# Three-bank activations with a second fc2 bank in the head, and the running sum of y moved behind the next scan

## What was changed

The head's eight results of fc1 per pair are made in three steps of three, three and two banks, which take turns between the first three banks of `ps_q` and of `ps_p`; one activation covers a whole step (1536, 1536, 1024 columns). fc2 has two banks of its own, `Q_BANK[3]` and `P_BANK[3]`, by the parity of the pair. It works a pair behind: its first half stands between the next pair's second and third fc1 step, its second half behind the third. A step of fc1 waits only for the activation two steps back. In the scan stage GpSimd's addition of a half waits, besides for its `hc`, for the end of the next half's scan.

```diff
--- before.py
+++ after.py
@@ -623,50 +623,61 @@
 
         HEAD_LOADS = 3 * (QUADS + 1)
 
+        FILLS = ((0, 3), (3, 3), (6, 2))
+        FC1_BANKS, FC2_BANK = (Q_BANK, P_BANK), (Q_BANK[3], P_BANK[3])
+
+        def fc1_step(q, p, n):
+            return 6 * q + 3 * p + n
+
         def load_head(sp, q, p):
 
             if first(q):
                 sp.wait_ge(s["pe_e"], pe_step(LAST - 1, QUADS, 3))
             else:
-                sp.wait_ge(s["pe_f"], 4 * q + 2 * p - 2)
+                sp.wait_ge(s["pe_f"], fc1_step(q - 1, p, 2) + 1)
             sp.wait_ge(s[f"xt_store{p}"], 16 * (QUADS * LAST + q + 1))
             sp.dma_start(xt_b[p], xt_dram[:, 2 * q + p, :]).then_inc(s[f"xb_load{p}"], 16)
 
-        def pe_fc1(pe, q, p, dh):
-
-            banks = (Q_BANK, P_BANK)[dh]
-            reached(pe, "f_act", 16 * q + 8 * p + 4 * dh - 4)
-            if dh == 0:
+        def pe_fc1(pe, q, p, n):
+
+            reached(pe, "f_act", fc1_step(q, p, n) - 1)
+            if n == 0:
                 pe.wait_ge(s[f"xb_load{p}"], 16 * (HEAD_LOADS + q + 1))
-            else:
-                reached(pe, "h_evac", 2 * q + p)
             settle(pe)
-            for a in range(4):
+            at, fills = FILLS[n]
+            for f in range(at, at + fills):
+                dh, a = f // 4, f % 4
                 for x in range(2):
                     c = 512 * (2 * dh + x)
-                    last = mm(pe, banks[a][64 * x:64 * x + 64, :], fc1[32 * a:32 * a + 32, :],
-                              xt_b[p][32 * a:32 * a + 32, c:c + 512], start=True, stop=True)
+                    last = mm(pe, FC1_BANKS[(3 * p + n) % 2][f - at][64 * x:64 * x + 64, :],
+                              fc1[32 * a:32 * a + 32, :], xt_b[p][32 * a:32 * a + 32, c:c + 512],
+                              start=True, stop=True)
             last.then_inc(s["pe_f"], 1)
 
-        def pe_fc2(pe, q, p):
-
-            pe.wait_ge(s["f_act"], 16 * q + 8 * p + 8)
+        def pe_fc2(pe, q, p, dh):
+
+            pe.wait_ge(s["f_act"], fc1_step(q, p, 2) + 1)
+            if dh == 0:
+                reached(pe, "h_evac", 2 * q + p - 1)
             settle(pe)
-            for u in range(8):
+            for u in range(4 * dh, 4 * dh + 4):
                 for g in range(4):
-                    last = mm(pe, P_BANK[3][32 * g:32 * g + 32, 0:128], fc2[:, 32 * u:32 * u + 32],
+                    last = mm(pe, FC2_BANK[p][32 * g:32 * g + 32, 0:128], fc2[:, 32 * u:32 * u + 32],
                               g_fc[p][:, 512 * u + 128 * g:512 * u + 128 * g + 128], start=(u == 0), stop=(u == 7))
-            last.then_inc(s["pe_h"], 1)
+            if dh:
+                last.then_inc(s["pe_h"], 1)
 
         def pe_head_round(pe, q):
 
-            pe_fc1(pe, q, 0, 0)
-            if not first(q):
-                pe_fc2(pe, q - 1, 1)
-            pe_fc1(pe, q, 0, 1)
-            pe_fc1(pe, q, 1, 0)
-            pe_fc2(pe, q, 0)
-            pe_fc1(pe, q, 1, 1)
+            for p in range(2):
+                pe_fc1(pe, q, p, 0)
+                pe_fc1(pe, q, p, 1)
+                behind = (q, 0) if p else (None if first(q) else (q - 1, 1))
+                if behind:
+                    pe_fc2(pe, *behind, 0)
+                pe_fc1(pe, q, p, 2)
+                if behind:
+                    pe_fc2(pe, *behind, 1)
 
         def pe_head(pe):
 
@@ -676,18 +687,18 @@
             pe_head_round(pe, 0)
             with pe.Fori(1, QUADS) as q:
                 pe_head_round(pe, q)
-            pe_fc2(pe, QUADS - 1, 1)
+            for dh in range(2):
+                pe_fc2(pe, QUADS - 1, 1, dh)
 
         def act_fc1(act, q):
 
-            for n in range(4):
-                p, dh = n // 2, n % 2
-                act.wait_ge(s["pe_f"], 4 * q + n + 1)
-                if dh == 0:
-                    reached(act, "pe_h", 2 * q + p - 1)
-                for a in range(4):
-                    c = 512 * (4 * dh + a)
-                    nc.scalar.activation(g_fc[p][:, c:c + 512], (Q_BANK, P_BANK)[dh][a], ACT.Gelu,
+            for p in range(2):
+                for n, (at, fills) in enumerate(FILLS):
+                    act.wait_ge(s["pe_f"], fc1_step(q, p, n) + 1)
+                    if n == 0:
+                        reached(act, "pe_h", 2 * q + p - 1)
+                    src = (ps_q, ps_p)[(3 * p + n) % 2]
+                    nc.scalar.activation(g_fc[p][:, 512 * at:512 * (at + fills)], src[:, 0:512 * fills], ACT.Gelu,
                                          bias=fc1_b[:, 0:1]).then_inc(s["f_act"], 1)
 
         def dve_head_out(dve, q, p):
@@ -695,7 +706,7 @@
             dve.wait_ge(s["pe_h"], 2 * q + p + 1)
             at = 128 * (2 * q + p)
             dst = h_t[:, at:at + 128] if isinstance(at, int) else h_t[:, bass.ds(at, 128)]
-            nc.vector.tensor_scalar(dst, P_BANK[3][:, 0:128], h_bias[:, 0:1], None, ALU.add).then_inc(s["h_evac"], 1)
+            nc.vector.tensor_scalar(dst, FC2_BANK[p][:, 0:128], h_bias[:, 0:1], None, ALU.add).then_inc(s["h_evac"], 1)
 
         def view(buf, at, n=HALF):
             return buf[:, at:at + n]
@@ -1140,12 +1151,19 @@
                 nc.gpsimd.tensor_tensor(v_t[:, r], v_t[:, r], l_t[:, r], ALU.add).then_inc(s["sum_ready"], 1)
             pool.wait_ge(s["y_start"], 1)
             nc.gpsimd.memset(marks[:, 1:2], 0.0).then_inc(s["y_added"], 1)
-            with pool.Fori(0, NSTATE) as n:
+
+
+            def add_to_y(n, h, scans):
+                r = slice(1024 * h, 1024 * h + 1024)
+                pool.wait_ge(s["unit_done"], 2 * n + h + 2)
+                pool.wait_ge(s["scan_done"], scans)
+                pool.wait_ge(s["y_added"], 2 * n + h + 1)
+                nc.gpsimd.tensor_tensor(y_t[:, r], y_t[:, r], hc[:, r], ALU.add).then_inc(s["y_added"], 1)
+            with pool.Fori(0, NSTATE - 1) as n:
                 for h in range(2):
-                    r = slice(1024 * h, 1024 * h + 1024)
-                    pool.wait_ge(s["unit_done"], 2 * n + h + 2)
-                    pool.wait_ge(s["y_added"], 2 * n + h + 1)
-                    nc.gpsimd.tensor_tensor(y_t[:, r], y_t[:, r], hc[:, r], ALU.add).then_inc(s["y_added"], 1)
+                    add_to_y(n, h, 2 * n + h + 2)
+            for h in range(2):
+                add_to_y(NSTATE - 1, h, 2 * NSTATE)
 
 
         def tail_store(sp):
```

## The program it belongs to

```python
def tok(coords, ...):                      # 64 images of 64x64 pixels, 3 channels in
    x = coords @ fc0_w + fc0_b             # 32 channels
    for sw, cw, cb in four_layers:
        x = gelu(spectral_conv(x, sw) + einsum('bchw,oc->bohw', x, cw) + cb)
    x = gelu(x @ fc1_w + fc1_b)            # 32 -> 64 channels: the head's fc1
    return x @ fc2_w + fc2_b               # 64 -> 1: the head's fc2

def attn(x, ...):                          # 16 states, a scan along each row of 64 pixels
    ...
    def step(h, inp):
        h = exp(dt * A) * h + (dt * u) * b_t
        y_t = sum(h * c_t, axis=-1)        # over the 16 states
    ...
    return (y + xc * D_skip) * silu(z) @ W_out.T + b_out

h = layernorm(tok(x) + attn(tok(x)))
h = layernorm(h + ffn(h))                  # 8 experts, the gate's best one counts
```

## Baseline

| what | us |
|---|---|
| median of 3 runs | 2073.12 (2072.54 to 2073.96) |
| profiled execution, its own time | 2079.28 |
| profiled execution, its span | 2077.3 |
| head, from the first fc1 to the first matmul of the tail | 1501.03 to 1710.83 |
| from one pair's fc1 into `ps_p` to the next pair's (1568.44 to 1574.83) | 6.39 |
| 1 MB load of a pair from DRAM, from issue to landing (median) | 5.0 |
| activation of 1024 columns out of PSUM (the tail's L1061, mean) | 1.11 |
| activation of 512 columns out of `ps_p` (L690, median) | 0.687 |
| scan on VectorE, mean of 32 | 3.39 |
| addition to `y_t` on GpSimd, median of 32 | 2.36 |

### Profiler output for the unedited kernel

The page is one execution under the profiler, slowest core; times in us unless marked ns, Lnnn a source line. Parts: engine busy times, 40 slices in busy tenths (PEclk is TensorE's granted clock), DMA queues, the critical chain, the costliest instruction groups (busy, mean ns, idle before and its releaser), DMA issues.

```text
span 2077.3 us, 180908 instructions
## 1 busy us (share of the span) xinstructions
PE 1749.5 (84%) x84186; PEld 1373.5 (66%) x84186; DVE 995.9 (48%) x1445; ACT 968.1 (47%) x1828; POOL 322.8 (16%) x265
## 2 busy tenths in 40 slices
PE   5899989998999799899997998999866665777685
PEld 5688878997777699877777998777633331222232
DVE  2444434554444355544443554444300007999748
ACT  1455544444555344445553444555577764222222
POOL 6011142001111500011115000111100001444100
PEclk8899998999999899999998999999999997999898
DMA  5444464674888756678886663888844430000000
GB/s 113 112 177 177 177 233 180 234 245 183 313 313 315 272 203 242 174 265 316 311 316 228 240 235 147 313 312 311 328 157 163 166 126 0 0 0 0 0 0 20
DMA packets 92560, 395.62 MB, mean 190 GB/s; under 512 B 29776, under 2 KB 46288, under 8 KB 46544
## 3 DMA queue, kind: packets, MB, share of 16 engines
q1 hardware_dynamic: 74064, 260.43, 36.8%
q10 hardware_dynamic: 18432, 134.23, 15.8%
HBM read 256.21 MB, written 138.41 MB: 190 GB/s over the span
## 4 chain that ended last, share of the span: by engine, by line
PE 57%; DMA 18%; DVE 12%; issue 7%; ACT 4%; POOL 0%; SPq 0%; DVEq 0%; ACTq 0%; POOLq 0%
PE ps_p L120 26%; PE ps_q L120 20%; DMA z_buf<-xt_scratch 16%; DVE z_buf L934 5%; PE ps_q L515 3%; PE ps_p L515 3%; DVE px_buf L931 2%; DMA px_buf<-xt_scratch 2%; PE ps_q L357 1%; ACT px_buf L690 1%; ACT g_b L690 1%; PE ps_p L846 1%; PE ps_p L808 1%; DVE h_t L698 1%; PE ps_q L149 1%
## 5 line engine op out<-in xcount | busy, mean ns | idle before, releaser
L391 DVE COPY z_buf<-ps_q 128x512 f32<-128x512 f32 x384 | 248.5, 688 | 348.9 <-PE ps_q L120 348.9
L120 PE MATMUL ps_q<-tabs,yt 40*32 40x64 f32 x32768 | 352.5, 228 | 28.3 <-issue 9.3
L120 PEld LDWEIGHTS ps_q<-tabs,yt 40*32 40x32 f32 x32768 | 334.4, 105 | 43.0 <-issue 42.9
L343 POOL COPY t_in<-modes 128x400 f32 (+1 forms) x132 | 119.0, 902 | 1231.1 <-PE ps_q L357 729.9
L458 ACT ACTIVATE px_buf<-ps_p 128x512 f32<-128x512 f32 x512 | 264.3, 603 | 94.8 <-PE ps_p L120 94.8
L120 PE MATMUL ps_p<-tabs,z_buf 64*64 64x64 f32 x16384 | 271.4, 221 | 0.0
L120 PEld LDWEIGHTS ps_p<-tabs,z_buf 64*64 64x64 f32 x16384 | 253.8, 136 | 8.8
L367 DVE COPY yt<-ps_q 40x320 f32<-40x320 f32 x264 | 127.6, 483 | 152.6 <-PE ps_q L357 150.8
L367 ACT COPY yt<-ps_q 40x320 f32<-40x320 f32 x264 | 111.3, 422 | 169.8 <-PE ps_q L357 168.3
L120 PE MATMUL ps_p<-z_buf,conv_w 32*32 32x512 f32 (+1 forms) x4096 | 151.0, 612 | 21.9 <-DMA z_buf<-xt_scratch 19.4
L391 ACT COPY z_buf<-ps_q 128x512 f32<-128x512 f32 x128 | 74.9, 585 | 175.7 <-PE ps_q L120 175.7
(11 more groups left out here) (208 smaller groups left out, 2270.0 us busy)
## 6 DMA issues: line engine op xcount, KB each, us to landing
px_buf<-xt_scratch SPq DMA_DIRECT2D x134, 1024.0 KB, 5.0
xt_scratch<-px_buf ACTq DMA_DIRECT2D x128, 1024.0 KB, 4.4
z_buf<-xt_scratch SPq DMA_DIRECT2D x96, 1024.0 KB, 5.1
w_raw<-in_sw SPq DMA_DIRECT2D x16, 400.0 KB, 10.4
px_buf<-in_x SPq DMA_DIRECT2D x4, 768.0 KB, 8.4
z_buf<-xr_scratch SPq DMA_DIRECT2D x128, 24.0 KB
xr_scratch<-z_buf SPq DMA_DIRECT2D x2, 768.0 KB, 8.3
xr_scratch<-g_b SPq DMA_DIRECT2D x2, 768.0 KB, 9.0
```

Source lines behind the costliest of these rows:

```text
L120: return pe.matmul(*a, skip_group_check=True, **k)
L343: nc.gpsimd.tensor_copy(dst, src).then_inc(s["t_in_ready"], 1)
L391: return copy(z_px.rearrange("p (w o) -> p w o", o=CH)[:, :, c:c + 8], SLOT[half][e].rearrange("p (w o) -> p w o", o=8))
```

## Measured

Run time went down by 3.9%.

| | before | after |
|---|---|---|
| median, us | 2072.83 (2072.02 to 2073.96, 4 runs) | 1992.78 (1985.21 to 1997.65, 4 runs) |
| profiled execution, span, us | 2077.3 | 1990.8 |

The ratio is 0.9612, 95% interval 0.9583 to 0.9642: 80 us less. The two profiled executions lie 86.5 us apart, because that of before took 2079.28 us, some 6 us above the median of its kernel.

The account below looks back on a forecast made before the run. The prediction took TensorE to bound the head at 4.95 us per pair, with the load near at 4.75, and GpSimd's addition to slow the scans. Head 46 plus scan 31 made 77 us: 1996 us, range 1970 to 2024.

Parts of the forecast that it names:

- two mechanisms: Head: ScalarE's wait for fc1 goes and activations merge, 46 us; scan stage: GpSimd's addition moves behind the scan, net 31 us.
- the limit it named for the head: Head: TensorE takes over from ScalarE as the limit, taken at 4.95 us per pair instead of 6.39.
- scan term: Scan stage: 31 scans each 1.05 us shorter, 32 us; the last addition ends about 1.2 later, net 31.
- ScalarE's wait for fc1: Head: 1.67 us per pair while fc1's second step, fc2 and the copy out follow one another; the change removes it.
- 46 forecast: Head: 32 pairs, each 1.44 us shorter, give 46 us.
- The forecast's own sum for the pair before: Head before: a pair of 6.39 us consists of eight activations (two times 2.42 us) and 1.67 us of waiting.
- ScalarE's work: Head: eight activations merged into three, 1.45 + 1.45 + 1.03, about 3.9 us per pair; ScalarE stops being the limit.
- the 0 to 8 I expected: Expectation for the run with one bank per activation: 0 to 8 us above the changed kernel's time.
- the bound by the load: Head: about 4.1 us between steps, 5.0 to land, 0.4 signalling, 9.5 us per buffer; with two buffers 4.75 per pair.
- 0.1 us of overlap: Scan stage: about 0.1 us of the moved addition may still reach into the next scan.
- The end: End of the scan stage: the last addition ends about 1.2 us later, reducing the scan gain from 32 to 31 us.
- strongest way to a slower kernel: Head: TensorE at its lower clock throughout, about 9.5 us per pair, time about 2140 us; slower overall given 0.02.

## Review

### Why the prediction held, and where its terms were off

The forecast was 1996 us, 77 us less; it became 1992.78 us, 80 less. Its two mechanisms, and the limit it named for the head, are borne out; its scan term was too small, and merging, which it gave no share, has one. The main cause is two waits taken off the path that sets the end, one in each stage: in the head TensorE and ScalarE no longer wait for each other in turn (a pair takes 4.95 us instead of 6.39), and in the scan stage VectorE's scan no longer runs beside GpSimd's addition (2.30 us in the mean instead of 3.39). With the change to the head alone the kernel took 49 us less (ratio 0.9793, 0.9749 to 0.9836), with the change to the addition alone 31 us less (0.985, 0.9808 to 0.9892).

- **Head, what goes away.** The forecast said that ScalarE's wait for fc1 goes, since fc1's second step, fc2 and the copy out of fc2's bank no longer follow one another, and that TensorE becomes the limit at about 4.95 us per pair. The trace shows 4.95 us where it was 6.39, and TensorE busy 40.00 of 40 us. The head fell from 209.80 to 162.59 us, 47.2 us, against 46 forecast. With fc2 put back behind its own pair, banks and merged activations kept, the head took 259.97 us: the lookahead carries the gain, and merging without it would lose time. No run took the separate banks away and kept the lookahead, so the share of the banks is not shown. (The forecast's own sum for the pair before, two times 2.42 and 1.67 us, is 6.51 and not 6.39: the records of neighbouring activations overlap by some 0.13 us.)
- **Head, merging.** The forecast gave merging no term of its own; it only lowered ScalarE's work to about 3.9 us per pair (in the trace after 1.44 + 1.42 + 1.11). With one bank per activation again the head took 173.28 us. So merging is worth 10.7 of the 47 us, more than the 0 to 8 I expected when I set up that run: a pair then took 5.29 us in the mean. ScalarE's eight activations, 4.73 us in that trace, lie under TensorE's 4.95, but the two engines wait for each other inside a pair, and near balance each wait counts.
- **Head, the load.** The forecast put the bound by the load at 4.75 us per pair, nearly TensorE's own. With the second half of fc2 left out a pair still took 4.63 us, and TensorE waited for the load ahead of most pairs (18 waits in 100 us). So the load was not yet the limit, and it was the next one.
- **Scan.** The forecast counted 31 slowed scans at 1.05 us each, 32 us, less 1.2 at the end. In the trace of the kernel before 30 scans were slowed, 15 by 1.13 us and 15 by 1.20 to 1.22; after, none loses more than 0.03, so 34.9 us went away in the scans. One scan too many and a price too low err in opposite ways. The price was too low because it let 0.1 us of overlap cost 0.1 us; every other scan does begin 0.16 us before the addition ends, but lasts only 0.03 us longer for it. (The rows of the forecast, 3.51 less 2.30 less 0.1, even give 1.11 and not 1.05.) The end cost 1.3 us, as forecast. From the first scan's start to the last one's the stage fell by 34.8 us: 33.6 by the 29 slowed scans in it, and 1.2 because VectorE waited 0.50 us instead of 1.74 for TensorE ahead of the second scan. That 1.2 is not the addition's: with only the addition moved, VectorE still waited 1.7 us there.
- **The other side.** The forecast's strongest way to a slower kernel, TensorE at its lower clock level through the whole head (9.5 us per pair, about 2140 us), did not come: the granted clock in the head was 0.96 to 1.00. (The lengths of fc2 it went by, 3.67 and 1.96 us, make 9.3 of 4.95, not 9.5.) It did come in part where fc2 had no lookahead: there stretches of 40 to 60 us had 0.76 to 0.96, and the same fc2 took 3.64 us instead of 1.96.
- **What the sum left out.** The tail up to its first scan is 2.5 us shorter in the trace after. This is not the change's: with the head of before and only the addition moved, that stretch took 42.5 us as well, and with the changed head but half of fc2 it took 44.2. It was the profiled execution of before in which TensorE entered the tail at the lower level (fc2 in 3.64 us, the tail's first matmuls at 1.97 us for four instead of 1.08); the run with half of fc2 also entered the tail with four at 1.97.

How much a scan loses to an addition can be read off four overlaps (overlap is the addition's end less the scan's start; loss is against the undisturbed 2.29 us):

| case | overlap, us | loss, us |
|---|---|---|
| addition of before, 1024 columns | 1.37 | 1.22 |
| the same, 512 columns | 0.27 | 0.13 |
| the same, 512 columns, the other half of the state | 0.19 | 0.05 |
| addition behind the next scan | 0.16 | 0.03 |

In all four the loss is the overlap less 0.13 to 0.15 us, and the other slowed scans of these traces lie within 0.01 us of it; scans that begin 0.07 to 0.09 us before the addition ends lose nothing. It is as if a scan that starts beside a running addition got nothing done until that ends, but for a first seventh of a microsecond. The multiplications with one operand in PSUM lose nothing beside the same addition: 1.21 to 1.22 us with it and without it.

It is not the scan as such. Ahead of the scan stage, in the trace before, VectorE's subtraction at L917 (1024 columns, both operands in SBUF) runs once beside the second of two earlier additions of GpSimd's and once without (timeline):

```profile
1738.97 5.95 POOL L1140 TENSOR_TENSOR modes<-modes 128x1024 f32<-128x1024 f32 x2 [247.70 <-ACT modes L1069]
...
1742.75 3.25 DVE L917 TENSOR_TENSOR px_buf<-px_buf,modes 128x1024 f32<-128x1024 f32 x1
...
1748.44 1.22 DVE L917 TENSOR_TENSOR px_buf<-px_buf,modes 128x1024 f32<-128x1024 f32 x1
```

It begins 2.17 us before that addition ends and lasts 2.03 us longer than without it. And the one that starts later is the one that pays: in the changed kernel the last addition to `y_t` took 3.29 us instead of 2.36, because VectorE's multiplication by the gate, both operands in SBUF, had begun 0.14 us ahead of it and kept its 1.23 us.

The Trainium skill, "SBUF — State Buffer", section "SBUF: two separate sides", says that VectorE and GpSimd share a pair of ports that is locked, not split, when a VectorE instruction has two SBUF inputs and GpSimd reads SBUF, and that the later one waits for the whole of the earlier. The trace agrees: the scan, with both inputs in SBUF, lost 1.22 of 1.37 us to the addition ahead of it, the last addition lost 0.93 of the 1.09 us beside the multiplication ahead of it, and the multiplications with one input in SBUF lost none.

### What to carry to other kernels

When two engines hand work to each other in turn, give the consumer's result a bank of its own and let the producer run one unit ahead before making the instructions larger: here the order alone decided between 4.95 and 7.3 us per unit, and the size of the activations was worth 0.3. Place GpSimd's work by what VectorE reads at that time: beside multiplications with one operand in PSUM the 2.36 us of an addition were free, beside a scan out of SBUF they cost 1.2, and an addition that starts just behind a VectorE instruction with both operands in SBUF is itself the one that waits (3.29 us instead of 2.36). After such a change find the next limit, as it may be close: the load was only 0.3 us per pair behind TensorE.

### What the runs showed of the hardware that was not expected

Executions of one and the same program differ by several microseconds, and the mean granted clock differs with them: of the eight executions of the kernel before on one chip, one took 2054.22 us at 0.951 and one 2070.95 us at 0.946. In one execution of the kernel with the changed head the first 16 us of the head had a granted clock of 0.58 (0.89 in the changed kernel's trace), and the head took 3.5 us longer than there. In the scan stage the clock went with the gaps between TensorE's own products: with gaps of mostly 2.2 us it was 0.91 to 0.92 and some products took 5.4 us instead of 3.7, with gaps of 0.95 to 1.13 us it was 0.99 to 1.00. Past the second scan that cost nothing: from there to the last scan VectorE waited for no product of TensorE in the traces before and after.
